# Complex mask stored as two planes, its squares written in pairs, and the eighth product summed on TensorE

**Profiler page.** The page is one execution under the profiler, slowest core; times in us unless marked ns, Lnnn a source line. Parts: engine busy times, 40 slices in busy tenths (PEclk is TensorE's granted clock), DMA queues, the critical chain, the costliest instruction groups (busy, mean ns, idle before and its releaser), DMA issues.

```text
span 2521.1 us, 67542 instructions
## 1 busy us (share of the span) xinstructions
PE 2344.1 (93%) x24762; PEld 2212.8 (88%) x24762; DVE 2119.0 (84%) x5567; ACT 2258.7 (90%) x3440; POOL 2106.5 (84%) x1920
## 2 busy tenths in 40 slices
PE   3999999999899999999989999999998999999997
PEld 2898998989889989999988899989988989899896
DVE  5788888888788888888878888888887888888886
ACT  5899999999799999999969999999997999999993
POOL 3789899888588898889858889898985888889984
PEclk9999999999899999999989999999999999999999
DMA  6577676676467667767647667676774667667672
GB/s 219 169 226 215 214 233 217 212 233 208 160 196 227 219 212 231 224 206 234 214 147 219 214 219 218 222 223 207 230 218 151 213 218 228 213 216 228 213 221 53
DMA packets 286161, 525.87 MB, mean 209 GB/s; under 512 B 16777, under 2 KB 150281, under 8 KB 285705
## 3 DMA queue, kind: packets, MB, share of 16 engines
q1 hardware_dynamic: 285832, 521.55, 66.0%
HBM read 486.41 MB, written 35.07 MB: 207 GB/s over the span
## 4 chain that ended last, share of the span: by engine, by line
PE 58%; ACT 17%; DVE 9%; issue 9%; DMA 4%; POOL 2%; SPq 1%; DVEq 0%; ACTq 0%; POOLq 0%
PE IS L729 18%; PE WR L687 11%; PE QT L687 8%; PE IS L687 6%; PE WR L753 6%; ACT squares L418 5%; ACT wT L424 5%; ACT expT L435 4%; DVE expT L1008 4%; PE IS L849 3%; PE IS L878 2%; ACT wT L429 2%; DMA z_rows<-zrow 2%; DMA zspread<-z_rows 2%; PE IS L859 2%
## 5 line engine op out<-in xcount | busy, mean ns | idle before, releaser
L546 POOL TENSOR_TENSOR qsum<-squares 128x1152 f32<-128x1152 f32 x352 | 742.8, 2110 | 99.5 <-ACT squares L418 99.3
L418 ACT ACTIVATE squares<-raw 128x2304 f32<-128x2304 f32 x352 | 743.0, 2111 | 12.1 <-POOL qsum L546 12.1
L552 POOL TENSOR_TENSOR wT<-wT,expT 128x768 f32<-128x768 f32 x352 | 645.4, 1834 | 106.0 <-ACT expT L435 104.9
L435 ACT ACTIVATE expT<-expT,negk 128x384 f32<-128x384 f32 x1056 | 638.8, 609 | 44.7 <-DVE negk L1013 42.3
L1008 DVE CUSTOM_DVE_ANT_0 expT<-QT,wT 128x384 f32<-128x384 f32 x1056 | 529.5, 551 | 106.5 <-ACT wT L429 81.7
L424 ACT ACTIVATE wT<-QT,tiny 128x1152 f32<-128x1152 f32 x352 | 428.5, 1217 | 61.0 <-PE QT L687 58.5
L729 PE MATMUL IS<-En,sig_even 128*128 128x193 f32 x2304 | 424.7, 334 | 27.7 <-DVE prod L1057 26.9
L687 PE MATMUL QT<-cst,qsum 128*128 128x128 f32 x3168 | 412.0, 276 | 23.7 <-POOL qsum L546 17.0
L729 PEld LDWEIGHTS IS<-En,sig_even 128*128 128x128 f32 x2304 | 372.3, 190 | 55.4 <-issue 54.3
L429 ACT ACTIVATE wT<-wT 128x1152 f32<-128x1152 f32 x352 | 410.9, 1167 | 11.1
L687 PEld LDWEIGHTS QT<-cst,qsum 128*128 128x128 f32 x3168 | 361.0, 143 | 30.0 <-issue 17.6
(11 more groups left out here) (161 smaller groups left out, 3151.7 us busy)
## 6 DMA issues: line engine op xcount, KB each, us to landing
raw<-L_knowledge_mask SPq DMA_DIRECT2D x352, 1152.0 KB, 7.2
zspread<-z_rows SPq DMA_DIRECT2D x344, 193.0 KB, 3.4
z_rows<-zrow SPq DMA_DIRECT2D x344, 96.5 KB, 3.1
dft<-dft_table SPq DMA_DIRECT2D x1, 1152.0 KB, 16.4
xall<-x SPq DMA_DIRECT2D x1, 576.0 KB
out<-xall SPq DMA_DIRECT2D x1, 576.0 KB, 4.9
cst<-consts_table SPq DMA_DIRECT2D x1, 516.0 KB
xall<-x SPq DMA_DIRECT2D x1, 480.0 KB
```

Source lines behind the costliest of these rows:

```text
L418: eng.activation(squares[:, :, :], raw[:, j % RAW, :, :], ACT.Square).then_inc(squares_ready, 1)
L435: e = eng.activation(a, a, ACT.Exp, bias=negk[:, j % 4, k:k + 1], accum_out=zsum[:, j % 4, k:k + 1])
L546: eng.tensor_tensor(qsum[:, j % 2, :, :], v[:, :, :, 0], v[:, :, :, 1], ALU.add).then_inc(qsum_ready, 1)
L552: eng.tensor_tensor(w[:, 0:2, :], w[:, 0:2, :], e[:, 0:2, :], ALU.mult)
```

**Old kernel.**

- time, median of 3 runs: 2538.35 us (2534.46 to 2538.41)
- profiled execution, its own time: 2522.91 us
- its span: 2521.1 us
- PE (TensorE matmul) busy: 2344.1 us, 93%
- PEld (TensorE weight load) busy: 2212.8 us, 88%
- ACT (ScalarE) busy: 2258.7 us, 90%
- DVE (VectorE) busy: 2119.0 us, 84%
- POOL (GpSimd) busy: 2106.5 us, 84%
- DMA, mean: 209 GB/s, 486.41 MB read
- granted TensorE clock: 0.987 of full speed

**Task.**

```python
x = gn(x)                                   # group norm, 32 groups of 12
sig = fft(x)
mask = softmax(|km|, axis=-2) * exp(1j * angle(km))
sm = einsum('bics,jcst->bijct', sig, mask)
tm = einsum('bjct,jcst->bjcs', sig, mask)
smearA = irfft((sig[:, None] * sm)[..., :193])
smearB = irfft((sig[:, :, None] * tm[:, None])[..., :193])
entangled = cos(pol) * smearA + sin(pol) * smearB
y = sum(mix * entangled + (1 - mix) * x[:, :, None], axis=2) / 8
x = x_before + y
```

**Change tried.** The mask comes to the device with its real and imaginary parts as two planes in each row (the host rearranges it; bytes and row length stay the same). Transposes on TensorE and the multiplications to En on VectorE then read contiguous floats. ScalarE reads the planes and writes the squares interleaved, so that GpSimd reads the same layout as before. In every channel, and not only in a layer's last, GpSimd leaves out the addition of the eighth product, and TensorE sums `acc` and `prod` together with twice the matmuls. `group_means` (once in a channel) is written in another form with the same result.

```diff
-ADDS = N - 1
+ADDS = N - 2
+def planes(mask):
+    v = mask.view(np.float32).reshape(N, C, S, S, 2)
+    return np.ascontiguousarray(np.moveaxis(v, 4, 3)).reshape(N, C, S, 2 * S)
...
-        raw = sb("raw", P, RAW, SCH, 2 * S)
-        squares = sb("squares", P, SCH, 2 * S)
+        raw = sb("raw", P, RAW, SCH, 2, S)
+        squares = sb("squares", P, SCH, S, 2)
...
         def adds(it):
-            return it * ADDS - it // C
+            return it * ADDS
...
-                eng.activation(squares[:, :, :], raw[:, j % RAW, :, :], ACT.Square).then_inc(squares_ready, 1)
+                eng.activation(squares[:, :, :, :].rearrange("p m t r -> p m r t"), raw[:, j % RAW, :, :, :],
+                               ACT.Square).then_inc(squares_ready, 1)
...
-                v = squares[:, :, :].rearrange("p m (t r) -> p m t r", r=2)
-                eng.tensor_tensor(qsum[:, j % 2, :, :], v[:, :, :, 0], v[:, :, :, 1], ALU.add).then_inc(qsum_ready, 1)
+                eng.tensor_tensor(qsum[:, j % 2, :, :], squares[:, :, :, 0], squares[:, :, :, 1], ALU.add).then_inc(qsum_ready, 1)
...
-                if c < C - 1:
-                    sum_over_j(it * N + N - 1, N - 1, it, c % 2)
...
-                v = raw[:, j % RAW, :, :].rearrange("p m (t r) -> p m t r", r=2)
+                v = raw[:, j % RAW, :, ri, :]
                 for k in range(SCH):
                     for m, n in ((0, P), (1, REST)):
                         a = at + k * stride + m * P
-                        last = turn(bank[:, a:a + n], v[0:n, m, k * P:(k + 1) * P, ri])
+                        last = turn(bank[:, a:a + n], v[0:n, m, k * P:(k + 1) * P])
...
             def finish_smears(it, par):
                 second_smear(it)
+                sum_smears(it, par, 2 * P).then_inc(t1_psum, 1)
+
+            def sum_smears(it, par, at):
                 eng.wait_ge(acc_done, past(adds(it)))
+                eng.wait_ge(prod_ready, past(it * N))
+                terms = [(of, v, to) for of in (acc[:, par, :, :], prod[:, :, :])
+                         for v, to in enumerate((ident, con("turned", ALLP)))]
                 for k, n in ((0, P), (1, REST)):
-                    for v, to in enumerate((ident, con("turned", ALLP))):
-                        last = eng.matmul(IS[0:n, (2 + k) * P:(3 + k) * P], acc[:, par, v, k * P:k * P + n], to,
-                                          start=(v == 0), stop=(v == 1))
-                last.then_inc(t1_psum, 1)
+                    for i, (of, v, to) in enumerate(terms):
+                        last = eng.matmul(IS[0:n, at + k * P:at + (k + 1) * P], of[:, v, k * P:k * P + n], to,
+                                          start=(i == 0), stop=(i == 3))
+                return last
...
-                v = raw[:, j % RAW, :, :].rearrange("p m (t r) -> p m t r", r=2)
-                eng.scalar_tensor_tensor(En[:, j % 2, 0, :, :], v[:, :, 0:HALF, 0], TINY, WN, ALU.add, ALU.mult)
-                eng.tensor_tensor(En[:, j % 2, 1, :, :], v[:, :, 0:HALF, 1], WN, ALU.mult).then_inc(En_ready, 1)
+                v = raw[:, j % RAW, :, :, 0:HALF]
+                eng.scalar_tensor_tensor(En[:, j % 2, 0, :, :], v[:, :, 0, :], TINY, WN, ALU.add, ALU.mult)
+                eng.tensor_tensor(En[:, j % 2, 1, :, :], v[:, :, 1, :], WN, ALU.mult).then_inc(En_ready, 1)
...
-                eng.tensor_scalar(gmean[:, :], gsum[:, at, :], 1.0 / GE, None, ALU.mult).then_inc(gmean_ready, 1)
+                eng.scalar_tensor_tensor(gmean[:, :], gsum[:, at, :], 1.0 / GE, nought[:, 0:1].to_broadcast([P, G]), ALU.mult, ALU.add).then_inc(gmean_ready, 1)
```

More of the change, by code:

```diff
@@ L170, in smear_layers @@
         idft = sb("idft", P, 2, 2, HALF)
+        nought = sb("nought", P, 1)
         tiny2 = sb("tiny2", P, 1)
@@ L345, in load @@
             def load(l, n, j):
-                eng.dma_start(raw[:, j % RAW, :, :],
+                eng.dma_start(raw[:, j % RAW, :, :, :].rearrange("p m r t -> p m (r t)"),
                               masks[l][j, n].rearrange("(m p) f -> p m f", p=P)).then_inc(raw_loaded[j % RAW], 16)
@@ L886, in end_layer @@
                 second_smear(it).then_inc(t1_psum, 1)
[L887 to L895, removed]
+                sum_smears(it, 0, 512).then_inc(last_psum, 1)
                 finish_y(it, 0)
@@ L960, in _ @@
             eng.memset(ones, 1.0)
+            eng.memset(nought[:, :], 0.0)
             eng.memset(keep[:, :], 0.0)
@@ L1319 @@
             if k == "knowledge_mask":
-                a = a.view(np.float32)
+                a = planes(a)
             par[k].append(give(f"L{l}_{k}", a))
```

**Estimate beforehand.** TensorE, busy 93% of the span and with 58% of the chain, was taken as the nearest thing to a bound; 98 us off for weight loads against 20 us on for the eighth product, net about 78, gave 2455 us, range 2405 to 2505.

**Effect.** Change in run time: +0.57%.

The changed kernel takes 2545.26 us in the median of 15 runs (2538.51 to 2555.02), the kernel before, on the same chip in the same runs, 2531.15 us (2526.59 to 2538.53). The ratio is 1.0057, with a 95% interval of 1.0047 to 1.0067: slower by about 14 us. The profiled execution has a span of 2543.1 us, at a granted clock of 0.99. A number behind an L is a line of the changed kernel; most lines have moved by 4 to 7.

A forecast was written before the change was run, and what follows sets the result against it.

The forecast's parts named there:

- 98 us off for shorter weight loads: TensorE's transposes of raw: 0.25 of each 0.80 us saved on 315 us of the chain, about 98 us.
- 20 us on for the eighth product: TensorE's sum at 40 channel ends: doubled matmuls add 42 us of work, perhaps half on the chain, 20 us.
- nothing for the square: ScalarE's square of 2304 elements, now written at a stride of two: 2111 ns taken as unchanged.
- the first term: TensorE's shorter weight loads for the transposes of raw: about 98 us off the chain.
- The strongest way to the other side: ScalarE's square slows to about 3.1 us, 0.96 us more a tile; ScalarE bounds, near 2750 us; slower had chance 0.11.
- 176 were forecast: TensorE's weight loads of raw: 0.50 us less a tile, x 352 = 176 us of its work.
- ScalarE's load caps the gain near 120 us: ScalarE's 2258.7 us of work plus its start and layer changes become the next limit, capping the gain near 120 us.
- GpSimd's 38 us less: GpSimd loses 40 additions of 947 ns, 38 us, mostly beside the path.
- no gain was forecast: VectorE's multiplications: strided En from raw takes 758 ns and contiguous Et 759, so no gain.

**Why the prediction was wrong.**

The forecast was a sum: 98 us off for shorter weight loads, 20 us on for the eighth product, nothing for the square, net about 78 us off. The time stated was 2455 us. Measured were 22 us off, 10 us on and 26 us on, in all 14 us on (2545 us against 2531). The main cause of the miss is the first term: the planes paid 22 us, where 98 were forecast. That alone would still have left the kernel a little faster (0.9955 of the time before); the square's strided write turned it slower.

**The direction: the square was taken as unchanged at 2111 ns.** That step failed. Written at a stride of two floats it takes 2377 ns. With the write of the square alone made contiguous again, the changed kernel took 0.9955 of the time before (0.9932 to 0.9977), with the strided write 1.0057 (1.0047 to 1.0067), so the write costs about 1.0%, 26 us. In the kernel before the strided write alone cost 16 us (1.0064, 1.0045 to 1.0084); the two costs hardly differ beyond their intervals. The square has a slot: ScalarE squares while VectorE makes the next magnitudes, and has 1.97 us for it. A square of 2.11 us nearly fits, and steps in the middle of a channel take 6.17 us; one of 2.38 us holds up the exponentials, and they take 6.34. The exponentials started more than 0.15 us after the maxima that they wait for in 87% of the tiles of the changed kernel, and in 23% with the write made contiguous. A shorter square gains nothing: with half its elements, written contiguously, the changed kernel took 0.9979.

The strongest way to the other side was named, a square slowed by its write. Its price was not right: it assumed the ratio of the strided to the contiguous weight load (0.80 to 0.55, a square of 3.1 us, 2750 us), and the write slowed the square by 13%.

**The gain: 98 us were read off TensorE's share of the chain, and the planes paid 22.** The transposes of raw had 12.5% of the chain of waits, 315 us, and 0.25 of every 0.80 us of that was counted as saved. The weight loads did shrink nearly as forecast, 0.80 to 0.55 or 0.60 us for six. In the two kernels that differ by the planes (both with the eighth product on TensorE and a contiguous square), the busy time of the weight loads fell by 139 us (2251.6 to 2112.3), where 176 were forecast, and that of the matmuls by 79 us (2383.2 to 2304.6). Of that, 21.6 us of time came out (2552.74 to 2531.15 us, give or take 8); between two kernels with the strided write and the eighth product on GpSimd it was about 15 us (1.0064 to 1.0003). The failed step is the one from share to gain: that TensorE had 58% of the chain before does not say how close the next path ran. A round of VectorE's magnitudes and ScalarE's exponentials, logarithm and root, 6.19 us long, was right beneath it. With the mask still interleaved and half of the square left out, three of the eight steps of a channel took 6.18 to 6.23 us by the median, and there planes changed the mean by 0.03 us at most; planes gained in longer steps, 0.18 and 0.12 us in two of them, and lost 0.20 us in another. The waits in the two kernels show where the saving went: VectorE waited 51 us less for TensorE's transposes (113.9 to 62.7), 17 us more for ScalarE's root (92.1 to 109.4) and 14 us more for zspread from the DMA (76.6 to 91.0), and TensorE waited 45 us more for VectorE (81.3 to 126.4, to have WR and SM free). That ScalarE's load caps the gain near 120 us was the wrong cap: with about 317 us less of that load the planes paid 14 us.

That round is not the whole story. Cut by about 0.64 us, with half the square, it made both layouts about 25 us faster (0.9979 to 0.9875 with planes, 1.0036 to 0.9938 without), and the planes still paid only 16 us. No single path was found that, once shortened, lets their saving through; several of nearly equal length seem to take turns, and which of them ends each step is left open.

**The eighth product on TensorE: about 20 us on the chain were forecast, 10 measured.** Alone it cost 10 us (1.0041, 1.0019 to 1.0063); put back on GpSimd in the changed kernel the time was 1.0003 (0.9979 to 1.0026) instead of 1.0057, 14 us. The size was near: 39 us of work, a quarter to a bit over a third of it in the time. What GpSimd's 38 us less are worth by themselves no run shows: each of these moves the work from one engine to the other.

**VectorE: no gain was forecast and none came**, 758 to 757 ns for En.

The three parts lead from one kernel to the next, eighth product +10 us, planes -22, strided square +26, so that they add up to the measured +14 is no proof of their sizes. Taken in another order they were +16 for the strided square, -15 for the planes, +14 for the eighth product: the signs hold, the sizes to some 8 us.

**What to carry to other kernels.**

An access pattern that is made contiguous for one engine is often made strided for another: before the trade, price the strided side too, by a run if no row shows it, above all when the strided instruction fills the gap that it runs in (here 2.11 us of square in a gap of 1.97). A chain of waits tells which path ended last, not by how much; where four engines are busy for 84 to 93% of the span, look for the serial rounds between them and their length per step, since a saving on one engine may pay only down to the next such round. An instruction that runs while its engine would wait anyhow can be free up to the length of that wait and dear beyond it, so making it shorter and making it longer don't weigh the same: here halving the square gained nothing, and 0.27 us more of it in each of 352 tiles cost 16 to 26 us.

**What the runs showed of the hardware.**

A stride of two floats costs differently by engine, in this kernel's float32. TensorE's weight load takes 204 to 216 ns strided and 142 to 143 contiguous. ScalarE's write of 2304 squares takes 2370 to 2385 ns strided and 2110 to 2111 contiguous. VectorE's instruction for En, which reads raw, takes 758 ns strided and 757 contiguous, no difference. The Trainium skill, "SBUF — State Buffer", in the note on cachelines in the section "Door 1: The DMA port swizzle", puts "how far you can stride for free" at four fp32 values. VectorE's reads of raw agree with it (758 and 757 ns), the weight loads (204 to 216 ns against 142 to 143) and ScalarE's write (2370 to 2385 ns against 2110 to 2111) do not, and the measurement decides.

The groups of weight loads by shape, first of the kernel before, with raw at a stride of two, then of the changed kernel, in planes; busy time, mean ns and idle time:

```profile
L687 PEld LDWEIGHTS WR<-cst,raw 65*128 65x128 f32 x1056 | 228.5, 216 | 0.0
...
L687 PEld LDWEIGHTS WR<-cst,raw 128*128 128x128 f32 x1056 | 215.9, 204 | 0.0
```

```profile
L691 PEld LDWEIGHTS WR<-cst,raw 128*128 128x128 f32 x1056 | 151.2, 143 | 0.0
L691 PEld LDWEIGHTS WR<-cst,raw 65*128 65x128 f32 x1056 | 150.9, 143 | 0.0
```
